# Second expert layer: one set of token lists becomes two, and the routing steps of the last chunks move between the first expert tiles

### What does this kernel compute?

```
x = x + attention0(layernorm(x))     # Gaussian-biased softmax attention, 16 heads
x = x + experts0(layernorm(x))       # 64 experts, 6 per token, and a shared one
x = x + attention1(layernorm(x))     # linear attention, feed-forward net of 4 x 128, dense layer
x = x + experts1(layernorm(x))       # 8 experts, 2 per token
```

```
router_logits = xf @ router_w.T                      # 4096 tokens x 8 experts
probs = softmax(router_logits); keep the 2 largest; divide by their sum + 1e-9
h = silu(xf @ gate_w[e] + gate_b[e]) * (xf @ up_w[e] + up_b[e])
y = sum over the 2 experts e of probs[e] * (h @ down_w[e] + down_b[e])
```

### What does the change do?

`LS` becomes 2. The tokens form two sets, chunks 0 to 3 and chunks 4 to 7, each with its own lists, its own table and (4096 - 8) // 128 + 8 = 39 tiles, 78 in all. The chunk loop ends one iteration behind the net; the routing steps that are left then (`ranks` 5, and all of chunks 6 and 7) are written between tiles of the first set. The first 24 tiles of GpSimd's loop begin with one `send` of chunks 5 to 7 each. The softmax shares are cut in five pieces and put between tiles too. The pairs of the first set are added between the last 16 tiles. Apart from this, `finish_stats` is replaced by `bn_aggr` in three places. The diff, cut to its core:

```
-LS = 1
+LS = 2
 # combine_and_attend, for a chunk and (with TB = 8) for a batch; the same in add_product(c)
-                finish_stats(dve, s, stats[:, tiles(c), :], ms[:, 0:2, tiles(c)], tmp, CH)
+                for k in range(CH):
+                    s.done(dve.bn_aggr(ms[:, c * CH + k, :], stats[:, c * CH + k, :]))
+                s.settle()
+                s.do(dve.tensor_scalar(rv[:, 0, tiles(c)], ms[:, tiles(c), 1], EPS, None, ALU.add))
...
-        RB, XB, YB = 4, 4, 4
+        RB, XB, YB = 4, 4, 8
+        FIRST_LATE = 5
+        row_bank = lambda c: ps[6] if c <= FIRST_LATE else ps[1]
+        rank_bank = lambda c: ps[2] if c < FIRST_LATE else ps[1]
...
 # GpSimd
-                if 0 <= c - 4:
+                if 0 <= c - 4 < FIRST_LATE:
                     for k in range(CH):
-                        send(c - 4, k)
+                        for a in range(2):
+                            send(c - 4, k, a)
             for n in range(ALL_TILES):
-                if LS == 1:
-                    while last:
-                        send(*last.pop(0))
+                c, at = FIRST_LATE + n // (2 * CH), n % (2 * CH)
+                if c < NC:
+                    send(c, at // 2, at % 2)
                 result_out(n)
...
 # TensorE
+            def count_tokens(l, at):
+                e.wait_ge(kown, ((l + 1) * CPS - 1) * KEY_STEPS + 2)
+                stand_alone(e)
+                e.matmul(at[:, 0:E1], ones[:], total[:, l, :], start=True, stop=True).then_inc(counted, 1)
-            for c in range(NC + 4):
+            for c in range(NC + 1):
+                if c == NC:
+                    count_tokens(0, ps[0])
...
             def turn_tile(n):
                 e.wait_ge(xld[n % XB], 16 * (n // XB + 1))
-                if n >= 2:
-                    e.wait_ge(xls, n - 1)
-                e.transpose(ps[n % 2][:, 0:P], xg[:, n % XB, 0:D], t["ident"][:]).then_inc(xturned, 1)
+                if n:
+                    e.wait_ge(xls, n)
+                e.transpose(ps[0][:, 0:P], xg[:, n % XB, 0:D], t["ident"][:]).then_inc(xturned, 1)
...
 # TensorE, at the end of tile n's iteration
+                if n == 0:
+                    ranks(5, NC)
+                elif n == 1:
+                    turn_rows(6)
+                elif n == 2:
+                    logits(6, NC)
+                elif n == 3:
+                    turn_rows(7)
+                elif n == 4:
+                    ranks(6, NC)
+                elif n == 5:
+                    logits(7, NC)
+                elif n == 7:
+                    ranks(7, NC)
+                elif n == 9:
+                    count_tokens(1, ps[1])
...
 # ScalarE, at the end of tile n's iteration
+                if n == 1:
+                    router_rows(6)
+                elif n == 3:
+                    router_rows(7)
+                elif n == 14:
+                    a.wait_ge(wown, 2)
+                    a.activation(ex[:], ex[:], ACT.Exp).then_inc(exd, 1)
...
 # VectorE: the chunk loop
+            for c in range(NC + 1):
+                if c == NC:
+                    table(0, ps[0])
+                if 0 <= c - 2 < NC:
+                    add_product(c - 2)
...
+            add_product(NC - 1)
 # VectorE, at the end of tile n's iteration
+                if n == 0:
+                    places(5)
+                    normalise_rows(7)
+                elif n == 2:
+                    pick(6)
+                elif n == 4:
+                    places(6)
+                elif n == 5:
+                    pick(7)
+                elif n == 7:
+                    places(7)
+                elif n == 9:
+                    table(1, ps[1])
+                elif n == 13:
+                    exponents()
+                elif n == 16:
+                    shares()
+                elif n == 18:
+                    shares_of_two()
+                elif n in (20, 22):
+                    share((n - 20) // 2)
                 if LS > 1 and n >= ALL_TILES - 16 and (n - ALL_TILES + 16) % 4 == 3 and n < ALL_TILES:
                     add_pairs((LS - 2) * CPS + (n - ALL_TILES + 16) // 4)
```

More of the change, by code:

```diff
@@ L1767, in statistics @@
                 dve.wait_ge(stat2, (b + 1) * TB)
-                finish_stats(dve, Steps(dve, own2, b * STATS_STEPS), stats2[:, bt, :], mv[:, :, bt], tmp2, TB)
+                s = Steps(dve, own2, b * MEAN_STEPS)
+                for k in range(TB):
+                    s.done(dve.bn_aggr(mr[:, b * TB + k, :], stats2[:, b * TB + k, :]))
+                s.settle()
+                s.done(dve.tensor_scalar(mr[:, bt, 1], mr[:, bt, 1], EPS, None, ALU.add))
+                assert s.n == MEAN_STEPS
             for i in range(NC + 4):
@@ L1959, in rstd, with send @@
             def rstd(c):
-                v = mv[:, 1, c * CH:(c + 1) * CH]
-                pool.wait_ge(own, (c + 1) * STATS_STEPS)
+                v = mr[:, c * CH:(c + 1) * CH, 1]
+                pool.wait_ge(own, (c + 1) * MEAN_STEPS)
                 pool.tensor_tensor(v, v, t["neg_half"][:, 0:CH], ALU.pow).then_inc(rst, 1)
-            def send(c, k):
-                if k == 0:
+            def send(c, k, a):
+                if (k, a) == (0, 0):
                     pool.wait_ge(kown, (c + 1) * KEY_STEPS)
                     stand_alone(pool)
[L1968 to L1972, removed]
+                pool.indirect_dma_start(
+                    out=t["slots"],
+                    out_offset=bass.IndirectOffsetOnAxis(ap=slot[:, c * CH + k, a:a + 1], axis=0),
+                    in_=rows[:, c % RB, k, :], in_offset=None).then_inc(scat[c % RB], 16)
             def result_out(n):
@@ L2235, in _ @@
                     turned_sources(c + 1)
-            a.wait_ge(wown, 2)
-            a.activation(ex[:], ex[:], ACT.Exp).then_inc(exd, 1)
             def high(n):
@@ L2292, in add_product @@
                 cs = slice(c * CH, (c + 1) * CH)
-                finish_stats(dve, Steps(dve, own, c * STATS_STEPS, alone=True), stats[:, cs, :],
-                             mv[:, :, cs], tmp, CH)
+                s = Steps(dve, own, c * MEAN_STEPS, alone=True)
+                for k in range(CH):
+                    s.done(dve.bn_aggr(mr[:, c * CH + k, :], stats[:, c * CH + k, :]))
+                s.settle()
+                s.done(dve.tensor_scalar(mr[:, cs, 1], mr[:, cs, 1], EPS, None, ALU.add))
+                assert s.n == MEAN_STEPS
             def normalise_rows(c):
@@ L2456, in add_pairs @@
                                                  op0=ALU.mult, op1=ALU.add).then_inc(done, 1)
+            for c in range(NC + 1):
+                if c == NC:
+                    table(0, ps[0])
+                if 0 <= c - 2 < NC:
+                    add_product(c - 2)
+                if c + 1 < NC:
+                    normalise(c + 1)
+                if c == 0:
+                    split_biases()
+                if 0 <= c - 4 < NC:
+                    places(c - 4)
+                if 0 <= c - 3 < NC:
+                    pick(c - 3)
+                if 0 <= c - 2 < NC:
+                    normalise_rows(c - 2)
+            add_product(NC - 1)
             for n in range(2):
```

136 lines of the change are left out of this document (69 added, 67 removed).

### What did one profiled run look like?

One profiled execution on the slowest core, in us unless ns is written; L12 is line 12 of the kernel. 1 busy time (PEld: TensorE's weight loads), 2 busy tenths in 40 slices (PEclk: granted clock), 3 DMA queues, 4 the chain that ended last, 5 costly groups with the idle time before them and its releaser, 6 DMA issues. The chain is left out here.

```text
span 1596.1 us, 29566 instructions
## 1 busy us (share of the span) xinstructions
PE 1299.6 (81%) x9485; PEld 740.5 (46%) x9485; DVE 1110.6 (70%) x2815; ACT 788.4 (49%) x1084; POOL 385.0 (24%) x527
## 2 busy tenths in 40 slices
PE   3679999999999899999999588138489679739993
PEld 2344444444444344444443455137346457628882
DVE  3559899998998789989891377853157655545555
ACT  1110677777777677777779343001034443114441
POOL 0131110011111001111000311347323144754552
PEclk9875899999999899999999888555599989859996
DMA  3000111111101111100111011638260000112225
GB/s 69 0 0 0 52 52 52 52 52 52 43 11 52 53 52 52 52 26 28 52 52 52 13 40 53 179 63 178 81 244 30 1 1 29 44 49 69 71 70 166
DMA packets 64216, 91.27 MB, mean 57 GB/s; under 512 B 11058, under 2 KB 43164, under 8 KB 64075
## 3 DMA queue, kind: packets, MB, share of 16 engines
q1 hardware_dynamic: 57195, 76.43, 14.3%
q0 software_dynamic: 6880, 13.02, 3.6%
HBM read 42.00 MB, written 49.05 MB: 57 GB/s over the span
## 5 line engine op out<-in xcount | busy, mean ns | idle before, releaser
L711 DVE TENSOR_REDUCE mx<-psum 128x1 f32<-128x512 f32 x1024 | 629.9, 681 | 77.8 <-PE psum L559 76.6
L666 ACT ACTIVATE probs<-psum 128x1024 f32<-128x1024 f32 x512 | 519.0, 1025 | 162.6 <-PE psum L583 155.8
L559 PE MATMUL psum<-akT,aqT 32*128 32x512 f32 x1024 | 395.1, 527 | 12.4 <-DVE mx L711 7.7
L599 PE MATMUL psum<-probs,vaug 128*32 128x256 f32 x4096 | 327.9, 399 | 0.1
L583 PE MATMUL psum<-aqT,akT 32*128 32x512 f32 x1024 | 260.7, 503 | 9.3 <-DMA aqT<-mT 5.0
L559 PEld LDWEIGHTS psum<-akT,aqT 32*128 32x128 f32 x1024 | 177.6, 193 | 74.4 <-DVE mx L711 54.8
L583 PEld LDWEIGHTS psum<-aqT,akT 32*128 32x128 f32 x1024 | 96.9, 185 | 215.0 <-issue 156.8
L301 POOL TENSOR_TENSOR scaled<-qkv,qscale 128x256 f32<-128x256 f32 x16 | 9.8, 615 | 577.0 <-ACT akT L651 576.9
L599 PEld LDWEIGHTS psum<-probs,vaug 128*32 128x32 f32 x4096 | 85.2, 109 | 123.4 <-issue 71.4
L1978 POOL DMA_INDIRECT pair_rows<-yo,dest x71 | 69.7, 982 | 78.3 <-DVE dest L2430 73.6
L1969 POOL DMA_INDIRECT slot_rows<-slotrows,slot x64 | 62.5, 976 | 28.8 <-issue 23.6
(11 more groups left out here) (324 smaller groups left out, 2039.3 us busy)
## 6 DMA issues: line engine op xcount, KB each, us to landing
slot_rows<-pads SPq DMA_DIRECT2D x32, 585.0 KB, 4.2
pick_rows<-zeros SPq DMA_DIRECT2D x48, 256.0 KB, 2.1
yk<-pick_rows SPq DMA_DIRECT2D x8, 1536.0 KB, 7.4
xg<-slot_rows SPq DMA_DIRECT2D x71, 65.0 KB, 1.8
token_rows<-xrow SPq DMA_DIRECT2D x8, 512.0 KB, 2.9
XO<-pair_rows SPq DMA_DIRECT2D x8, 512.0 KB, 4.5
w1b<-in_w1T SPq DMA_DIRECT2D x8, 352.0 KB, 5.9
w1b<-in_w3T SPq DMA_DIRECT2D x8, 352.0 KB, 7.2
```

The source lines that it names most:

```text
L559: last = e.matmul(bank[:], qT[u % NG][r, i * P:(i + 1) * P], kT[u % NG][r, c * 512:(c + 1) * 512], start=True, stop=True)
L599: last = e.matmul(ctxp[h * R:(h + 1) * R, q], vaug[g][:, kt, h, :], probs[:, (2 * k + h // 2) % SLOTS, h % 2, q], start=(kt == 0 and part ...
L666: a.activation(probs[:, n % SLOTS, :, :], scores[:, n % 2, :, :], ACT.Exp)\
L711: dve.reduce_max(mx[:, h, i, c:c + 1], bank[:], X_AXIS).then_inc(tp_free, 1)
```

### What were the times without the change?

| what | value |
|---|---|
| median of three runs | 1612.14 us |
| the profiled execution | 1598.14 us, its span 1596.1 us |
| chunk loop of the net up to the last scatter (of the span) | about 1279 to 1424.6 us |
| tile loop, first transposition to last scatter issued | 1427.7 to 1571.2 us |
| end: pairs loaded, added, stored | 1572.5 to 1596.1 us |
| TensorE busy, whole span | 1299.6 us (81%) |
| VectorE / ScalarE / GpSimd busy | 1110.6 / 788.4 / 385.0 us |

### What was expected?

TensorE bounds the tile loop at 1.91 us a tile; between net and tiles the kernel waits for routing and GpSimd's sends. The terms sum to -22.6 us, 1575.5 from the profiled execution, 1589.5 with 14.0 carried over; range 1568 to 1612.

### Faster or slower?

Faster: a run takes 1.1% less time than it did.

| | before | after |
|---|---|---|
| median | 1611.53 us (4 runs) | 1588.78 us (4 runs) |
| ratio | | 0.9889, 95% interval 0.9855 to 0.9923 |
| median, both measured again | 1604.18 us (11 runs) | 1586.1 us (7 runs), ratio 0.9890 (0.9864 to 0.9915) |
| profiled execution, its span | 1598.14, 1596.1 us | 1593.17, 1591.3 us |

The change brings 1.1% by the recorded ratio, some 18 us of before. The two medians of the first row lie 22.8 us apart, which would be 1.4%; I go by the ratio, since it comes with an interval. Forecast were -22.6 us and a median of 1589 us.

A forecast was written before the change was run, and what follows sets the result against it.

The forecast's parts named there:

- The start: Between net and tiles: the first set needs only chunks 0 to 3, so the first tile is transposed at 1384.5; -43.2 us.
- `low` behind VectorE: At the first tile: VectorE's queue, with the table first, delays `low` to 3.0 us behind the transposition, before 0.86; +2.1 us.
- Late steps on TensorE: In the tile loop: the added turn_rows, logits, ranks and second count are paid whole, as TensorE is full; +7.6 us.
- Rival A: In the loop: late steps on TensorE, table, Exp and pairs all fall into gaps; sum -36.2 us, 1576; chance 0.14.
- B: In the loop: every added VectorE piece stops the tiles for its whole length; sum +4.0 us, 1616; chance 0.1.
- The second table: Between tiles on VectorE: 4.2 us of table, less 1.57 of slack and 0.3 of the count beside it; +2.3 us.
- Rival D: In the first 24 tiles: TensorE's clock stays at its lower level; sum +23 us, 1635; chance 0.06.
- The Exp: Between two Silu on ScalarE: two function table changes and the Exp take 3.0 us, partly covered by slack; +1.4 us.
- Pairs in the loop: Between late tiles on VectorE: four chunks of pairs, each 2.11 us less 1.57 of slack; +2.2 us.
- The rule of 1.57 us of slack: In the loop: a VectorE piece between two tiles is free up to 0.70 + 0.87 = 1.57 us.
- The end: Behind the loop: half of the pair additions remain, -8.4 us, with 0.4 given back for four stores; -8.0 us.
- Rival C: In the first 24 tiles: GpSimd sets the pace, 15 us behind but covered; with longer sends sum -18 us, 1594; chance 0.1.

The follow-up runs named there:

- The second set alone: The kernel before with LS = 2 and nothing else, routing, both tables and softmax still ahead of the first tile; ratio 1.0071 (1.0038 to 1.0105).
- the Copy: The kernel after with the Exp replaced by a Copy; first to last gate_up 163.9 us, against 166.1 in after.
- the halves: The kernel after with the first set's pair additions cut in halves, their loads eight tiles earlier; tile 24 to last 102.2 us, end 20.2.

### Why was the prediction right, and where not?

**The start, -43.2: right.** The first transposition was foretold for 1384.5 and came at 1385.3 on before's scale; `gate_up` of tile 3 came 38.0 us earlier, as said. The chain is the one forecast: chunk 3's last send stood where it was taken, and from there to the transposition it took 0.8 us longer. The second set alone shows what this rests on: with the late steps, the second table and the softmax still ahead of the tiles it brought 7.0 us.

**`low` behind VectorE, +2.1, measured -0.2.** The step that failed is the one that took `add_product` at 2.77 us, from before, twice, while `bn_aggr` was booked apart as a few tenths. With `bn_aggr` an `add_product` takes 2.2 us (1388.41 to 1390.61), so 1.0 us goes from this chain; normalising was 0.3 shorter than taken, and the table ended 0.5 sooner. On the other side the transposition came 0.8 later, so less of the queue showed behind it. With `bn_aggr` undone the queue from the table's end to `low` took 10.25 us, against 10.5 in the prediction, and `low` came 2.3 us late. So the term was right for the kernel without `bn_aggr`. What `bn_aggr` saves, 0.5 us a chunk, counts just where VectorE's queue is what the tiles wait for: the first `gate_up` comes 0.5 to 1.0 us sooner with it, as much as the -0.5 that it was given for the whole kernel.

**Late steps on TensorE, +7.6: right.** Doubling them cost 6.5 of 7.3. Rival A is out, and so is B: the pieces of VectorE that stand beside these steps bring no wait over 0.2 us.

**The second table, +2.3: too low.** TensorE waited 2.20, as said; 3.0 goes when the table is spread, and the clock's fall is 0.9 more. The rule of the prediction counts one wait of TensorE, for `hid`; a second follows ahead of the next `gate_up`, 0.31 and 0.35 us in the two executions in which the clock did not fall. Rival D had named the clock, at +23 for the sum; here a fall costs 0.9 us at the table and, in the one execution that has it, 1.8 behind the Exp, since the clock is back within some 4 us.

**The Exp, +1.4: measured 1.7**, by the Copy. The change of table itself is as read: 1.28 us, and ScalarE gone from 1441.28 to 1444.30, 3.02 us as worked out. Here too a second wait, of 0.38, follows the first of 1.22.

```profile
1441.28 1.28 ACT L2322 ACT_TABLE_LOAD   x1
1442.57 0.42 ACT L2322 ACTIVATE ex<-ex 128x256 f32<-128x256 f32 x1
1443.01 1.28 ACT L2299 ACT_TABLE_LOAD   x1
1444.30 0.38 ACT L2299 ACTIVATE sil<-psum 128x256 f32<-128x256 f32 x1
```

The Trainium skill (ScalarE: Activation LUTs, What ACT_TABLE_LOAD costs) has 2.66 us for a switch; the two loads in this row begin 1.73 us apart, the Exp of 0.42 between them, so the trace goes on disagreeing.

**Pairs in the loop, +2.2: measured 3.0**, by the halves, and for three chunks where four were counted. The rule of 1.57 us of slack holds on its free side: a piece of 1.13 us costs nothing. A piece of 2.18 costs 1.0 where 0.61 was worked out, by the same second wait.

**The end, -8.0: measured -6.0.** Two things were missed. `add_pairs(3)` stands ahead of the last two results (1.3 us, by the halves), and the four stores cost 1.3 us, not 0.4. With both mended the end is 19.3, that is -8.2.

**Rival C** was put at too short a lag and covered: 15 us behind less the late steps' 11 leave 4. From the end of the copy of tile 23's result to the end of GpSimd's instruction that sends it are 8.7 us, 7 more than in steady tiles (timelines of VectorE and GpSimd):

```profile
1464.61 0.29 DVE L2499 COPY yo<-psum 128x128 f32<-128x128 f32 x1
```

```profile
1472.56 1.00 POOL L1991 DMA_INDIRECT pair_rows<-yo,dest  x1 [0.30 <-issue]
```

It did not decide, because the late steps slowed the tiles (2.5 us each up to tile 24) and eight buffers stood behind it; with four, 2.9 us of it come out, and with two sends a tile 8.5.

**The sum.** Without `bn_aggr` the terms say -22.1 from `product(6)` on; the stages give -16.7. The start is 1.3 better (`low`, less a transposition 0.8 late). The loop is 4.8 worse: most of it, some 2.5 us, between tiles 9 and 24 (the table with the clock's fall, the Exp), 1.3 from tile 60 on, with the pairs, 0.6 from tile 24 to 60, where nothing was expected, and 0.7 in the first three tiles, less 0.3 behind them. In those three the clock came back only behind the `gate_up` of tile 2, at about 1409, and in before within it. The end is 2.0 worse. What of this is the table, the Exp, the pairs and the end the runs show; the rest is read from the stages alone. That the median was met so closely, 1588.8 for 1589.5, owes something to chance. That before's profiled execution was an early one, as the 14.0 us carried over from it to the median assume, the traces bear out in part: ahead of the net the second set alone, with the same code there, was 7.0 us later, and the 13 others 10.6 in the mean. But the scatter there, 23 us, is as large as the change.

### What carries over to other kernels?

A gap ahead of a stage is often two queues at once: the second set alone, with the late steps, the tables and the softmax still on the path, brought 7 us at the start, less than its seven more tiles cost (13.4), and both together brought 42. What is moved into a full loop is paid there in full on the engine that fills it, and on the others it was free here only up to the slack that one tile shows, so cut it into pieces of that size and put the longest beside an added step of the full engine. Where the stages ahead scatter by more than the change is worth, measure from a fixed point in the program; here that repeats within half a microsecond.

### What did the runs show of the hardware?

- **The clock falls after the same gap in one execution and not in the next.** So it is at the table and behind the Exp, as told above. In attention's tail too TensorE waits 1.91 and 1.11 us, in after and with the table in pieces alike. From 1270 to 1275 and on to 1279 the granted clock is 0.76 and 0.50 in after and 1.00 twice in the other, and the same 16 matmuls take 3.78 and 2.05 us:

```profile
1272.14 1.51 PE L1575 MATMUL psum<-ident,k1e 128*128 128x128 f32 x8 [1.91 <-ACT k1e L1656]
1274.76 3.78 PE L1583 MATMUL psum<-vtok,ktok 128*128 128x128 f32 x16 [1.11 <-ACT ktok L1661]
```

```profile
1272.59 1.07 PE L1575 MATMUL psum<-ident,k1e 128*128 128x128 f32 x8 [1.91 <-ACT k1e L1656]
1274.77 2.05 PE L1583 MATMUL psum<-vtok,ktok 128*128 128x128 f32 x16 [1.11 <-ACT ktok L1661]
```

  It cost 2.5 us (42.1 instead of 39.6 to the net's start) in 5 of 11 executions with `bn_aggr`, and came in none of 3 without it. Whether `bn_aggr` has to do with it stays open.
- **The attention stages scatter, and the clock with them.** From 400 to 1000 us of the span the mean granted clock was 0.90 in the three executions that reached the last `vrec` latest (1263.3 to 1267.1) and 0.92 to 0.94 in the eleven others (1244.0 to 1256.5). Why it differs from one execution to the next stays open.
